# The order of the first batch's work in a fused decoder layer, changed on all engines

**Trace summary.** How to read it: one execution, slowest core, us unless ns; L and a number is a source line. 1 busy time by engine, 2 the same in 40 slices (tenths; PEclk the granted TensorE clock), 3 DMA queues, 4 the chain that set the end, 5 groups by cost and what they waited for, 6 DMA issues and landing times.

```text
span 235.3 us, 4072 instructions
## 1 busy us (share of the span) xinstructions
PE 216.1 (92%) x1380; PEld 157.7 (67%) x1380; DVE 183.9 (78%) x568; ACT 119.0 (51%) x211; POOL 94.6 (40%) x99
## 2 busy tenths in 40 slices
PE   7999997879989899799899999998998999999991
PEld 2554765736555568567656777875566999889980
DVE  6299689999989869999999889988965878562123
ACT  2444465789896871118965644667734411224100
POOL 8400037649045540432441526268292245122621
PEclk9999999999999999999999999999999999999999
DMA  4799100000000016000001060000000600006001
GB/s 136 248 356 307 62 8 14 24 0 3 0 3 5 19 29 202 0 0 3 1 24 28 0 221 29 0 1 0 3 0 20 207 22 1 3 24 223 4 0 45
DMA packets 12207, 13.39 MB, mean 57 GB/s; under 512 B 2445, under 2 KB 11418, under 8 KB 11674
## 3 DMA queue, kind: packets, MB, share of 16 engines
q1 hardware_dynamic: 12186, 13.13, 18.0%
HBM read 11.18 MB, written 1.09 MB: 52 GB/s over the span
## 4 chain that ended last, share of the span: by engine, by line
PE 45%; DVE 5%; ACT 4%; issue 3%; POOLq 0%; POOL 0%; ACTq 0%; DVEq 0%
PE MU L1319 11%; PE MG L1319 9%; PE MU L1332 4%; PE MG L1332 4%; PE AV L1276 3%; PE SA L1332 3%; PE ST L1261 3%; ACT wgu_expo_silu L636 2%; PE AV L1301 2%; PE SA L1242 2%; PE AV L1158 2%; DVE negm L898 2%; PE SA L1158 1%; PE AV L1352 1%; DVE work L823 1%
## 5 line engine op out<-in xcount | busy, mean ns | idle before, releaser
L470 POOL TENSOR_TENSOR wd_hid<-hid,cb 128x512 f32<-128x512 f32 x20 | 25.7, 1301 | 46.4 <-DMA cb<-comb_dram 25.2
L636 ACT ACTIVATE wgu_expo_silu<-ST,cexp 128x512 f32<-128x512 f32 x64 | 40.3, 687 | 8.0 <-PE ST L1261 8.0
L898 DVE TENSOR_REDUCE negm<-SA 128x2 f32<-128x512 f32 x64 | 41.0, 682 | 1.6 <-PE SA L1242 1.2
L664 ACT ACTIVATE wgu_expo_silu<-MG 128x512 f32<-128x512 f32 x20 | 12.0, 598 | 45.4 <-PE MG L1319 45.4
L417 POOL TENSOR_TENSOR qs<-qs,qm 128x512 f32<-128x512 f32 x11 | 14.0, 1272 | 48.7 <-DVE qm L869 39.5
L976 DVE TENSOR_TENSOR hid<-MU,wgu_expo_silu 128x512 f32<-128x512 f32 x20 | 13.8, 690 | 17.6 <-PE MU L1319 15.3
L1261 PE MATMUL ST<-qx,kmask 128*128 128x256 bf16 x128 | 23.0, 274 | 4.7 <-ACT wgu_expo_silu L636 2.8
L818 DVE MAX8 top<-work 128x8 f32<-128x256 f32 x72 | 26.7, 413 | 0.0
L823 DVE MATCH_REPLACE8 work<-top,work 128x256 f32<-128x256 f32 x64 | 25.7, 408 | 0.0
L447 POOL TENSOR_TENSOR rstd<-vare,halfneg 128x2 f32<-128x2 f32 (+1 forms) x16 | 10.2, 639 | 37.6 <-DVE vare L923 37.5
L1242 PE MATMUL SA<-kmask,qx 128*128 128x512 bf16 x64 | 21.9, 381 | 3.4 <-DVE negm L898 3.4
(11 more groups left out here) (212 smaller groups left out, 477.2 us busy)
## 6 DMA issues: line engine op xcount, KB each, us to landing
cb<-comb_dram SPq DMA_DIRECT2D x4, 1152.0 KB, 5.7
x_sb<-in_x_dram SPq DMA_DIRECT2D x2, 512.0 KB, 4.8
wgu_expo_silu<-in_L_ffn_w_gate_dram SPq DMA_DIRECT2D x1, 1024.0 KB, 8.7
wgu_expo_silu<-in_L_ffn_w_up_dram SPq DMA_DIRECT2D x1, 1024.0 KB, 8.7
wd_hid<-in_L_ffn_w_down_dram SPq DMA_DIRECT2D x2, 512.0 KB, 6.4
out_dram<-yo SPq DMA_DIRECT2D x8, 128.0 KB, 1.7
wqkv_avT_attn<-in_L_attn_W_qkv_dram SPq DMA_DIRECT2D x1, 512.0 KB, 5.1
kmask<-k SPq DMA_DIRECT2D x32, 16.0 KB, 1.8
```

The lines of the kernel that those rows point to most:

```text
L470: pool.tensor_tensor(hid[:, 2 * f:2 * f + 2, :], hid1[:, n % RING, :, :], weight, ALU.mult).then_inc(hid_done, 1)
L636: release(act.activation(expo[:, h % ER, :, :], src[:, :].rearrange("p (t s) -> p t s", t=QT), ACT.Exp, scale=cexp[:, 0:1]), ("st", b, h))
L898: release(dve.tensor_reduce(negm[:, t, h:h + 2], src[:, :].rearrange("p (h s) -> p h s", h=2), AX.X, ALU.max, negate=True), ("s", b, i))
```

**Starting point.**

- time, median of 3 (lowest, highest): 236.71 us (236.27, 237.45)
- profiled execution: its time; its span: 237.15 us; 235.3 us
- busy in the span: PE 216.1, PEld 157.7, DVE 183.9, ACT 119.0, POOL 94.6 us
- granted TensorE clock, mean: 0.999 of full speed
- first query scores / first exponential of batch 0: 38.27 / 49.34 us
- first normalization of heads (L930): 66.82 us
- second norm of batch 0 (L961): 78.25 us
- first expert matmul (L1319), first VectorE product (L976): 81.78, 87.26 us

**Task.**

```python
# x: (4, 256, 256) f32; ctx_512: (4, 256, 64) f32
x = layernorm(x + attn(x))                 # 16 heads of 16
x = layernorm(x + graph(ctx_512, x))
x = layernorm(x + experts(x))              # 8 experts of 128, top 2, and a shared one of 256

def act_quant(x):                          # one scale for the whole tensor
    scale = max(abs(x)) / 448.0
    return (x / scale).astype(float8_e4m3fn), scale
# attn: q, k, v = x @ W_qkv, each through act_quant (over all 4 batches);
#   softmax(q8 @ k8.T * (q_scale * k_scale) / 4) @ v8 * v_scale @ W_out + b_out
# graph: sim = ctx @ (Wq.T @ Wk) @ ctx.T / 16; threshold = 76th largest of each row
#   A = sigmoid(sim) * (sim >= threshold); A = (A + A.T) / 2
#   (1 - gamma) * x + gamma * A
# experts: top 2 of x @ gate_w.T, softmax weights,
#   sum of w_down(silu(w_gate x) * (w_up x)), plus the gated shared expert
```

**Patch.**

- The last absolute maximum of keys is taken from PSUM, not from ScalarE's copy; ScalarE's copy of that bank waits for it.
- `row_maxima` and `query_scores` go by pairs of heads, both query tiles of a pair in turn, and wait for each pair's keys and each half's queries; the scalings of queries and keys wait only for the inverse scales.
- VectorE: row maxima of batch 0 come between the maxima of values and ahead of the seventh top-8 round; the grid steps ("rounders") of batch 2's keys come before the normalization of heads, those of its queries after the second norm, where one double step stood ahead of the residual.
- TensorE: similarities(1) ahead of the transpose of maxima; values(0) after the broadcast; the first query scores ahead of similarities(2) and (3); three of the ten gate and up weight transposes (7 to 9) later, among the key scores; the router weights' transpose after the projection; dummy matmuls in AV0, later MU.
- ScalarE: copies, scalings and exponentials in the matching order. GpSimd: the grid step of batch 2's keys ahead of that of batch 1's values.

Not in the list below are the renamed semaphores, the move of `on_grid(2, 1)` on GpSimd, and `rounders(2, 1)` in place of `rounders(1, 2)` ahead of `row_maxima(1, 11, 13)`.

```diff
                     sp.dma_start(kmask[HD * hh:HD * (hh + 1), b % 2, hh:NH:HG, :],
-                                 k8[HD * hh:HD * (hh + 1), :, :]).then_inc(km_done[hh // 4], 16)
+                                 k8[HD * hh:HD * (hh + 1), :, :]).then_inc(km_done[hh // 2], 16)
...
-                if kind < 2 and b >= 2:
-                    pool.wait_ge(both_rounders_done, b - 1)
+                if kind < 2 and b > 2:
+                    pool.wait_ge(both_rounders_done, b - 2)
                 else:
...
-                act.wait_ge(scales_done, 2 if kind < 2 else 3)
+                act.wait_ge(scales_done, 1 if kind < 2 else 3)
                 if b >= 1:
...
             for n in range(2, 8):
+                if n == 7:
+                    act.wait_ge(last_peak, 1)
                 qk_out(n)
                 if n == 4:
                     tanh_sim(0)
-            values_out(0)
             similarities(1)
             context_across(1)
             scale_qkv(0, 1)
             scale_qkv(0, 0)
-            for n in range(1, 4):
-                values_out(n)
+            values_out(0)
+            context_q(1)
+            weigh_sim(0)
+            values_out(1)
             scale_qkv(1, 1)
-            context_q(1)
+            values_out(2)
+            values_out(3)
+            weights_out(0)
+            scale_qkv(1, 0)
+            weights_out(1)
+            weights_out(2)
             similarities(2)
-            scale_qkv(1, 0)
+            weights_out(3)
+            scale_qkv(0, 2)
             similarities(3)
-            weigh_sim(0)
-            for n in range(6):
-                weights_out(n)
-            scale_qkv(0, 2)
-            for n in range(6, NWG):
-                weights_out(n)
+            weights_out(4)
+            weights_out(5)
             maxima_out(0, 0)
-            exponentials(0, 0, 6)
+            weights_out(6)
+            exponentials(0, 0, 2)
+            weights_out(7)
+            exponentials(0, 2, 4)
+            weights_out(8)
+            exponentials(0, 4, 6)
+            weights_out(9)
+            exponentials(0, 6, 7)
             maxima_out(0, 1)
-            exponentials(0, 6, 8)
+            exponentials(0, 7, 8)
             weights_out(NWG)
...
             exponentials(0, 12, 14)
-            weights_out(NWG + 3)
+            scale_qkv(2, 1)
             exponentials(0, 14, NH)
+            maxima_out(1, 0)
             weights_out(NWG + 4)
-            gates_out()
+            attended(0, 1)
             scale_qkv(1, 2)
-            attended(0, 1)
-            maxima_out(1, 0)
             scale_wout()
             for b in range(B):
                 nxt, second = b + 1 < B, b + 2 < B
-                if second:
-                    scale_qkv(b + 2, 1)
-                    scale_qkv(b + 2, 0)
                 if b == 0:
                     exponentials(1, 0, 2)
                     attention_across(0)
+                    weights_out(NWG + 3)
                     exponentials(1, 2, 4)
+                    scale_qkv(2, 0)
                     maxima_out(1, 1)
+                    gates_out()
                     exponentials(1, 4, 8)
...
                 else:
+                    if second:
+                        scale_qkv(b + 2, 1)
+                        scale_qkv(b + 2, 0)
                     if nxt:
...
                 for i in range(first, last):
-                    g, t, hp = i // (2 * HG // 2), (i // (HG // 2)) % 2, i % (HG // 2)
+                    g, t, hp = i // (2 * HG // 2), i % 2, i // 2 % (HG // 2)
                     h = g * HG + 2 * hp
...
                 hf, kind, g = n // 4, (n // 2) % 2, n % 2
+                if n == 7:
+                    src = full(dve, ("qk", n))
+                    dve.tensor_reduce(amax[:, kind, 2 * hf + g:2 * hf + g + 1], src[:, :], AX.X, ALU.max,
+                                      apply_absolute_value=True).then_inc(last_peak, 1)
+                    break
                 m = abs_max(kind, 2 * hf + g, ("qk", n), qkraw[:, kind, g, hf * 512:(hf + 1) * 512])
                 if n < 3:
                     topk_rounds(0, n + 3, n + 4)
                 if n == 4:
                     gamma_step = gamma_factors()
             after(m)
+            dve.wait_ge(last_peak, 1)
             dve.tensor_reduce(amax3[:, 0:2], amax[:, 0:2, :], AX.X, ALU.max).then_inc(amax_done, 1)
             src = full(dve, ("mx", 0))
             release(dve.tensor_reduce(gmax[:, :], src[0:2, 0:P], AX.X, ALU.max), ("mx", 0))
             read_out(dve, ("mx", 0))
             dve.tensor_scalar(gdiag[:, :], ident[0:2, 0:2], gmax[:, 0:1], None, ALU.mult).then_inc(gmax_done, 1)
-            m = abs_max(2, 0, ("v", 0), vraw[:, 0:2, :].rearrange("p t c -> p (t c)"))
             src = full(dve, ("mx", 1))
...
             quantize_first()
+            m = abs_max(2, 0, ("v", 0), vraw[:, 0:2, :].rearrange("p t c -> p (t c)"))
             m = abs_max(2, 1, ("v", 1), vraw[:, 2:4, :].rearrange("p t c -> p (t c)"))
+            rounders(1, 1)
             m = abs_max(2, 2, ("v", 2), vraw[:, 4:6, :].rearrange("p t c -> p (t c)"))
+            row_maxima(0, 0, 1)
             m = abs_max(2, 3, ("v", 3), vraw[:, 6:8, :].rearrange("p t c -> p (t c)"))
             after(m)
             dve.tensor_reduce(amax3[:, 2:3], amax[:, 2, :], AX.X, ALU.max).then_inc(amax_done, 1)
+            row_maxima(0, 1, 2)
             src = full(dve, ("mx", 2))
             release(dve.tensor_reduce(gmaxv[:, :], src[0:1, 0:P], AX.X, ALU.max), ("mx", 2))
-            rounders(1, 1)
+            row_maxima(0, 2, 3)
             src = full(dve, ("mx", 3))
             release(dve.tensor_scalar(scale3[:, 2:3], src[:, 0:1], 1.0 / FP8_MAX, None, ALU.mult), ("mx", 3))
             read_out(dve, ("mx", 3))
             dve.reciprocal(inv3[:, 2:3], scale3[:, 2:3]).then_inc(scales_done, 1)
+            row_maxima(0, 3, 8)
+            split_maxima(0, 0)
+            rounders(1, 0)
+            row_maxima(0, 8, 10)
+            rounders(0, 2)
+            row_maxima(0, 10, NSF)
+            split_maxima(0, 1)
             topk_rounds(0, 6, 7)
-            row_maxima(0, 0, 1)
-            rounders(1, 0)
-            row_maxima(0, 1, 9)
-            split_maxima(0, 0)
-            row_maxima(0, 9, 12)
-            rounders(0, 2)
-            row_maxima(0, 12, NSF)
-            split_maxima(0, 1)
             row_maxima(1, 0, 2)
...
                     heads_out(0)
+                    rounders(1, 2)
                     row_maxima(1, 13, NSF)
                     split_maxima(1, 1)
-                    rounders_of_queries_and_keys(2)
                     residual1(0)
                     adjacency_sum(0)
                     residual2(0)
                     norm2(0)
+                    rounders(2, 0)
                     topk_rounds(1, 0, 2)
...
                 if first == 0:
-                    if b < 2:
-                        pe.wait_ge(quantized[0], 2 * (b + 1))
-                    else:
+                    if b >= 2:
                         pe.wait_ge(q_moved, 16 * 4 * (b - 1))
                     if b == 0:
                         pe.wait_ge(ones_rows, 16 * HG)
                 for i in range(first, last):
-                    g, t, hp = i // (2 * HG // 2), (i // (HG // 2)) % 2, i % (HG // 2)
+                    g, t, hp = i // (2 * HG // 2), i % 2, i // 2 % (HG // 2)
                     u = hp // 2
-                    if g == 0 and t == 0 and hp % 2 == 0:
-                        pe.wait_ge(km_done[u], 16 * 4 * (b + 1))
+                    if g == 0 and t == 0:
+                        pe.wait_ge(km_done[hp], 16 * 2 * (b + 1))
+                        if b < 2 and hp % 2 == 0:
+                            pe.wait_ge(quantized[0], 2 * b + u + 1)
                     h = g * HG + 2 * hp
...
-            values(0)
+            similarities(1)
             great_transpose(0, amax3[:, 0:2])
-            similarities(1)
             context_across(1)
             pe.wait_ge(gmax_done, 1)
             pe.wait_ge(consts, 5)
             dst = begin_fill(pe, ("mx", 1))
             end_fill(pe.matmul(dst[:, 0:2], ones[0:2, :], gdiag[:, :], start=True, stop=True), ("mx", 1))
+            values(0)
+            context_q(1)
             for n in range(1, 4):
                 values(n)
-            context_q(1)
+            query_scores(0, 0, 2)
+            weights_across(0)
             great_transpose(2, amax3[:, 2:3])
-            similarities(2)
+            query_scores(0, 2, 3)
+            weights_across(1)
             read_out(pe, ("mx", 2))
             dst = begin_fill(pe, ("mx", 3))
             end_fill(pe.matmul(dst[:, 0:1], ones[0:1, :], gmaxv[:, :], start=True, stop=True), ("mx", 3))
+            query_scores(0, 3, 4)
+            weights_across(2)
+            similarities(2)
+            query_scores(0, 4, 5)
+            weights_across(3)
+            query_scores(0, 5, 6)
             similarities(3)
-            query_scores(0, 0, 2)
```

(67 more changed lines are left out.)

**After the run.** Change in run time: +1.0%.

The changed kernel takes 239.27 us (median of 8 runs, 238.95 to 240.98) against 237.41 us (8 runs): ratio 1.0102, 95% interval 1.0082 to 1.0122. It is slower, by 1.0%. The ratio weighs all runs of both kernels and is not the quotient of the two medians (1.0078): the eight times of the kernel before lie in two groups, 236.3 to 236.7 and 237.4 to 237.5 us, and its median falls into the upper one.

The account below looks back on a forecast made before the run. The prediction took a chain through VectorE with little slack, from 26 us until the experts begin at 82 us, as the bound. Gains summed to 1.5 to 2.5 us, less new waits, giving 234.6 us, range 232.6 to 237.0.

Parts of the forecast that it names:

- The front: Up to the quantized keys: last maximum 0.6 us, earlier broadcast up to 0.6, first scaling 0.3; together 1.5 us won.
- The step that failed: From quantized keys to the normalization of heads (66.82 us before): heads come some 2.0 us sooner.
- the sum: Whole change: 1.5 to 2.5 us won, less new waits where ScalarE's copies pace TensorE's transposes.
- From heads to the second norm: 0.5 us more won: a pair of double passes of 0.69 us leaves, a pair over single tiles comes.
- The router: Queries' pair now ahead of the router delays it by up to 0.9 us; about half may reach the experts.
- The way to the other side: TensorE, with scores between transposes awaiting ScalarE, stalls over 2 us; about 238.5 us; chance 0.12 for slower.

Follow-up runs that it names:

- the front alone: Kernel before, plus only: last maximum read off its bank, first similarities ahead of the maxima's transpose, values' matmuls behind the broadcast, scaling awaiting only inverse scales; ratio 0.9980.

**Why the prediction was wrong.**

The prediction was 234.6 us (range 232.6 to 237.0), with a chance of 0.12 for slower; measured were 239.27 us against 237.41, ratio 1.0102.

**The cause.** From 50 to 55 us VectorE is busy 4.77 of 5 us. Its row maxima empty the two PSUM banks into which TensorE writes the query scores, and ScalarE's exponentials need the key scores that stand behind those in TensorE's list, which runs in order. The change put other VectorE work (a top-8 round; grid steps, the rounding to the fp8 grid) between row maxima where both banks are full, so that TensorE stops, and ScalarE behind it: from 44 us to past the second norm TensorE's query scores wait 4.2 us for row maxima, 0.2 before (from 28 to 44 us it was 1.6 us before, and is nothing now). From the end of the last matmul of keys to the first product of the experts, the kernel before takes 62.3 us and the changed one 64.4 at full clock (read from a variant with dummy matmuls in TensorE's waits, whose clock did not fall); from that product to the last one both are equal to 0.03 us. The 2.1 us are: 1.5 won ahead of the quantized keys, 2.4 lost from there to the first normalization of heads (35.2 us before, 37.6 after at full clock), and 1.2 lost from the heads to the product (20.4 and 21.6). Putting single steps back gives their shares: with one top-8 round returned ahead of the fourth row maximum the ratio falls from 1.010 to 1.0055; with two grid steps moved out of the way of the projection and the router besides, to 1.003; with the exchange of the grid steps of batch 1's values and batch 2's keys undone as well, to 1.0014. TensorE's waits for row maxima over that stretch fall with it, from 4.2 to 3.0 us with the round back and to 2.1 with the two steps moved besides; undoing the exchange leaves them at 2.1. The largest part is the top-8 round: 0.7 of the 2.1 us at the first product. The last 0.4 us are not explained.

**The front: right in size.** It said that the last maximum off its bank, the earlier broadcast and the scaling that does not wait for the product of scales win 1.5 us up to the quantized keys. They did: 6.64 to 5.13 us behind the last matmul of keys. It also said that query scores start near 36 us (they start at 35.03, against 38.27 before), and that the exponentials come forward: 3.7 us, from 49.34 to 45.64.

**The step that failed: that VectorE's chain would pass this on, so that the heads come 2.0 us sooner.** At full clock they came 0.9 us later. It counted VectorE's work, found it unchanged, and took less idle time ahead for less time in all. But VectorE's order decides when the two score banks come free, and so when TensorE and ScalarE go on. A grid step of 0.52 and 1.37 us between two row maxima made TensorE wait 1.40 us, a top-8 round made it wait 1.17, and ScalarE waited for the key scores behind them, in the profiled execution 5.8 us from 44 to 82 us (1.2 us over the same work before), since those stand in the same list. Where the scores themselves are late the same round costs less: put ahead of the fourth row maximum, with waits of VectorE of 0.83 and 0.54 us for scores right behind it, it brings the heads 0.7 us sooner and the kernel is 1.1 us faster. Even the front alone, put into the kernel before, won 0.4 us of its 1.5 at the heads (236.65 us, ratio 0.998); the values' matmuls had moved behind the broadcast, and VectorE waited 0.52 and 1.04 us for their copies, which no run tests as the reason. The traces do not tell in full why exponentials that start 3.7 us sooner bring the heads no sooner even with the round back.

**The GpSimd neighbour was left out of the sum.** A grid pass of VectorE over 128x512 that takes 0.43 us alone took 1.37 beside GpSimd's 2.73 us (two instructions) on the queries. It began 0.24 us after the first of GpSimd's two instructions and ended at 47.78 us, 0.2 us after that one if the two share the 2.73 us evenly. The kernel before has one such pass (1.38 us at 36.40), the changed kernel two (33.69 and 46.41), the second of them between row maxima. The Trainium skill ("SBUF — State Buffer", "SBUF: two separate sides") says that a VectorE instruction in a two-port mode and a GpSimd instruction exclude each other for the length of a whole instruction; the trace agrees with that for this pass. With the values' grid step moved behind the last row maximum the second one was gone, and the median stayed (239.37 us): TensorE waited 1.97 us at the next piece of work, a top-8 round, and the mean granted clock was 0.986 to 0.992 in all four executions, against 0.994 to 1.000 in six of the eight of the changed kernel. Against the profiled execution of the changed kernel, whose clock fell as well, the heads came 0.8 us sooner. With the top-8 round already ahead of the fourth row maximum and the late grid steps moved, the same edit brought nothing (237.57 us against 237.64), as the first attention then waited 1.31 us for the values.

**From heads to the second norm: wrong in sign.** It gave 0.5 us more for a double pass replaced by a pair over one tile. It took 11.8 us instead of 11.4: the pair of passes stands directly behind the heads and so ahead of the last three row maxima, the last query score waits for those, and the projection stands behind that score in TensorE's list. The residual moved from 5.0 to 6.0 us behind the heads. With the pair behind the maxima it was back at 5.0 (238.59 us for that edit and the queries' pair ahead of the second norm, without the top-8 round), but then the second batch's attention waited for its values on GpSimd; only with the old exchange did most of the time return.

**The router: right in size, wrong in what passes.** It gave the router up to 0.9 us of delay, from the queries' grid pair ahead of it, and half of that reaching the experts. From the second norm to the first product it was 9.0 us before and 9.9 after: all of it. Moving that pair ahead of the norm did not win it back: the norm was sooner, but this part then took 10.2 us, since the transposes of its result stand behind key scores of batch 1 in TensorE's list.

**The way to the other side was named, with the wrong releaser.** It said that TensorE might stall for more than the 2 us that are won, behind ScalarE's copies, for 238.5 us. TensorE did stall, behind VectorE's maxima (4.2 us from 44 us to past the second norm); its matmuls' waits for ScalarE there fell from 2.9 to 1.3 us. That VectorE could be the one to stall it was to be read from the trace of the kernel before: VectorE was busy 4.79 of 5 us there, and its maxima empty only two score banks.

**The clock: a consequence, not the cause.** In the profiled execution TensorE was busy 0.95 us of the two from 52 to 54, with long waits for VectorE's maxima, and was then granted 1.2 GHz for most of the time until 58 us; an attention group took 1.94 us in place of 1.07. With 15 dummy matmuls in the waits it stayed at 2.4 GHz there and the first product of experts came 1.4 us sooner, but the median remained 239.29 us. The Trainium skill ("TensorE: Matmul & The Clock Gate", "What's actually happening") says that the gate follows how busy the array has been; the two traces agree.

**What to carry to other kernels.**

When one engine drains a small ring of banks and the others work in order, counting its busy time is not enough: ask, for each piece of work placed between two drains, who stands behind the next bank in the feeder's list. Place other work where the feeder itself is late (VectorE had 0.8 and 0.5 us of such gaps at 40 and 42 us), not where all banks are full. A gain ahead of such a stretch must be followed to the last wait of the stretch, since here 1.5 us became 0.4 us in the best case; and an exchange of two steps is read by what each of them releases on the third engine.

**What the runs showed of the hardware that was not expected.**

- One and the same kernel seems to be granted 1.2 GHz after its waits in some executions and 2.4 GHz in others. Two of eight took about 1.7 us more than the rest, with a mean granted clock of 0.992; one of them was profiled, and its trace shows 0.55 and 0.59 of full speed from 54 to 58 us. The other six have 0.994 to 1.000; none of them was profiled, but the variant whose trace shows full speed in that stretch has 0.994.
- One VectorE pass took 0.43 us alone and 1.37 or 1.38 us beside GpSimd, once in the kernel before and twice in the changed one.
